# Causal attention in an audio tower: mask and router on parts of TensorE's array, and two copies in another order

### Which function is being tuned?

```python
h = h + _L0_attn_ref(_layernorm(h, axis=-1), ...)      # second stage
...
scores = jnp.einsum('bhqd,bhkd->bhqk', q_c, k_c) * scale
scores = jnp.where(allowed[None, None], scores, -jnp.inf)
attn = jax.nn.softmax(scores, axis=-1)
chunks.append(jnp.einsum('bhqk,bhkd->bhqd', attn, v_c))
...
return y @ Wo + bo
...
logits = xf @ router_w.T                               # xf: the rows of layernorm(h) after the second stage
```

### What was edited?

The mask matmul of each bank, 128 rows by 128, becomes sixteen matmuls on 32x32 parts of the array: the mask is block-wise identity times mask, so that part (g, c) writes 32 query rows c of bank g. The mask is laid out for this on the host. It is issued by a function of its own, ahead of the scores.

The router no longer accumulates four matmuls of 128 rows into one. Each of the four writes its partial product, transposed, to 32 partitions of bank 5 (the router's eight columns are padded to 32); VectorE copies these 128x128 values out as `parts`; one more matmul between mask and scores adds the four parts into bank 6, and ScalarE copies the logits out. The weighing now waits for VectorE's copy of the parts.

On VectorE the maxima move ahead of the low half of y and of the norm of h2. On ScalarE the exponentials of the last group of heads move into the next iteration, behind the copy of xn and ahead of the copy of v.

```diff
-            for g in range(NG):
-                last = nc.scalar.copy(mask_16[:, g, :], mask_f[:])
-            last.then_inc(consts_16, 1)
+            nc.scalar.copy(mask_16[:], mask_f[:]).then_inc(consts_16, 1)
...
+            def take_logits(t):
+                act.wait_ge(logits_full, t + 1)
+                nc.scalar.copy(logits[:, bass.ds(t * NE, NE)], bank[6][:, P:P + NE]).then_inc(logits_taken, 1)
+
+            def exps(t, groups):
+                for g in groups:
...
             def iteration(i, new, mid, routed, next_norm):
-                if new:
-                    take_v(i)
                 if routed:
                     take_xn2_T(i - 3)
                 if mid:
+                    exps(i - 1, (3,))
+                if new:
+                    take_v(i)
+                if mid:
                     take_probs_T(i - 1)
                     take_recip_T(i - 1)
                 if new:
                     take_qT_kT(i)
                 if next_norm:
                     xT_high(i + 1)
+                if routed:
+                    take_logits(i - 3)
                 if mid:
                     y_high(i - 1)
                 if new:
-                    exps(i)
+                    exps(i, (0, 1, 2))
...
-            def take_logits(t):
-                dve.wait_ge(logits_full, t + 1)
-                nc.vector.tensor_copy(logits[:, bass.ds(t * NE, NE)], bank[5][:, PAIR:PAIR + NE]).then_inc(logits_taken, 1)
+            def take_parts(t):
+                dve.wait_ge(parts_full, t + 1)
+                nc.vector.tensor_copy(parts[:], bank[5][:, PAIR:PAIR + P]).then_inc(parts_taken, 1)
...
-                    take_logits(i - 3)
+                    take_parts(i - 3)
                 if mid:
                     scale_y(i - 1)
                 if next_norm:
                     xT_low(i + 1)
+                if new:
+                    maxima(i)
                 if mid:
                     y_low(i - 1)
                 if late:
                     norm_h2(i - 2)
-                if new:
-                    maxima(i)
...
-            def scores(t):
+            def mask(t):
                 if not known(t) or t > 0:
                     pe.wait_ge(pT_taken, 4 * t)
-                for g in range(NG):
-                    nc.tensor.matmul(bank[g][:], ident_16[:], mask_16[:].rearrange("p g k -> p (g k)"), start=True, stop=False)
+                    pe.sem_inc(pe_held, 1)
+                for c in range(4):
+                    for g in range(NG):
+                        r, q = slice(HD * g, HD * g + HD), slice(HD * c, HD * c + HD)
+                        nc.tensor.matmul(bank[g][q, :], ident_16[r, r], mask_16[r, c].unsqueeze(1).to_broadcast([HD, 4, P]), start=True, stop=False)
+
+            def scores(t):
                 pe.wait_ge(qT_taken, t + 1)
...
-                    pe.wait_ge(logits_taken, t - 1)
+                    pe.wait_ge(parts_taken, t - 1)
...
+                    pe.wait_ge(parts_taken, t)
+                for kt in range(KT):
+                    last = nc.tensor.matmul(bank[5][kt * HD:(kt + 1) * HD, PAIR:PAIR + P], router_sb[:, kt], xn2_T[:, kt], start=True, stop=True)
+                last.then_inc(parts_full, 1)
+
+            def add_parts(t, new):
+                pe.wait_ge(parts_taken, t + 1)
+                if new:
+                    pe.wait_ge(kT_taken, t + 4)
+                else:
+                    pe.wait_ge(h2_done, min(t + 2, NTILE))
                     pe.wait_ge(logits_taken, t)
-                for kt in range(KT):
-                    last = nc.tensor.matmul(bank[5][:, PAIR:PAIR + NE], xn2_T[:, kt], router_sb[:, kt], start=kt == 0, stop=kt == KT - 1)
-                last.then_inc(logits_full, 1)
+                nc.tensor.matmul(bank[6][:, P:P + NE], parts[:], part_sum[:], start=True, stop=True).then_inc(logits_full, 1)
...
+                    mask(i)
+                if routed:
+                    add_parts(i - 3, new)
...
-        "mask": f(np.where(p[None, :] <= p[:, None], 0.0, -1e30)),
+        "mask": f(np.tile(np.where(p[None, :] <= p[:, None], 0.0, -1e30).reshape(4, HD, P).transpose(1, 0, 2), (4, 1, 1))),
+        "part_sum": f(np.eye(HD)[p % HD][:, :NE]),
```

More of the change, by code:

```diff
@@ L483, in causal_attention @@
         wo_hi, wo_lo = sb("wo_hi", [P, KT, D], F32R), sb("wo_lo", [P, KT, D], F32R)
-        ident, mask_f, cos_sb, sin_sb, bq_sb, bk_sb, bv_sb, router_sb = (small[n] for n in ("ident", "mask", "cos", "sin", "bq", "bk", "bv_col", "router"))
+        ident, mask_f, cos_sb, sin_sb, bq_sb, bk_sb, bv_sb, router_sb, part_sum = (small[n] for n in ("ident", "mask", "cos", "sin", "bq", "bk", "bv_col", "router", "part_sum"))
         ident_16 = sb("ident_16", [P, P], BF16)
-        mask_16 = sb("mask_16", [P, NG, P], BF16)
+        mask_16 = sb("mask_16", [P, 4, P], BF16)
         minus_half = sb("minus_half", [P, 1])
@@ L505, in causal_attention @@
         xn2_T = sb("xn2_T", [P, KT, P])
+        parts = sb("parts", [P, P])
         zeroed, consts_16 = sem("zeroed"), sem("consts_16")
@@ L523, in causal_attention @@
         xn2_T_full, xn2_T_taken = sem("xn2_T_full"), sem("xn2_T_taken")
+        parts_full, parts_taken = sem("parts_full"), sem("parts_taken")
         logits_full, logits_taken = sem("logits_full"), sem("logits_taken")
-        dve_held, pool_held = sem("dve_held"), sem("pool_held")
+        dve_held, pool_held, pe_held = sem("dve_held"), sem("pool_held"), sem("pe_held")
         known = lambda t: isinstance(t, int)
@@ L650, in take_qT_kT @@
                 nc.scalar.copy(kT[:], bank[6][:, 0:P]).then_inc(kT_taken, 1)
-            def exps(t):
-                for g in range(NG):
+            def take_logits(t):
[3 more added lines that the diff above has]
+                for g in groups:
                     act.wait_ge(max_done, 4 * t + g + 1)
@@ L678, in iteration @@
             def iteration(i, new, mid, routed, next_norm):
+                if routed:
+                    take_xn2_T(i - 3)
+                if mid:
+                    exps(i - 1, (3,))
                 if new:
                     take_v(i)
-                if routed:
-                    take_xn2_T(i - 3)
                 if mid:
@@ L924, in project_out @@
                 pe.wait_ge(y_lo_done, t + 1)
+                if not known(t) or t > 1:
+                    pe.wait_ge(logits_taken, t - 1)
                 if known(t) and t == NTILE - 1:
@@ L1394, in shape_constants @@
     }
-SMALL = {"ident": [P, P], "mask": [P, P], "cos": [P, HD], "sin": [P, HD], "bq": [P, D], "bk": [P, P], "bv_col": [P, 1], "bo": [P, D], "router": [P, KT, NE]}
+SMALL = {"ident": [P, P], "mask": [P, 4, P], "part_sum": [P, NE], "cos": [P, HD], "sin": [P, HD], "bq": [P, D], "bk": [P, P], "bv_col": [P, 1], "bo": [P, D], "router": [P, KT, HD]}
 TABLES = {"before": [P, P], "expert_m8": [P, NE], "expert_low": [P, NE, NE], "rows_full": [P, NTILE], "part_1": [P, 1], "part_pad": [P, 1],
@@ L1479, in laid_out @@
         "bo": repeated(L0_attn_bo),
-        "router": by_rows(L0_ffn_router_w.T),
+        "router": by_rows(np.pad(np.asarray(L0_ffn_router_w).T, ((0, 0), (0, HD - NE)))),
         "w12": c(w12.reshape(NTILE, P, D)),
```

### What did one profiled run look like?

One profiled execution on the slowest core, in us unless ns is written; L12 is line 12 of the kernel. 1 busy time (PEld: TensorE's weight loads), 2 busy tenths in 40 slices (PEclk: granted clock), 3 DMA queues, 4 the chain that ended last, 5 costly groups with the idle time before them and its releaser, 6 DMA issues. The chain is left out here.

```text
span 1502.6 us, 32075 instructions
## 1 busy us (share of the span) xinstructions
PE 1374.6 (91%) x10161; PEld 1074.2 (71%) x10162; DVE 809.6 (54%) x1574; ACT 775.6 (52%) x2986; POOL 612.3 (41%) x736
## 2 busy tenths in 40 slices
PE   6999999999998389999999999983689999999995
PEld 6988988898897268787877777762456666666663
DVE  5455445545545267777777777747333333333332
ACT  6666676766765067777777777751122222222221
POOL 1244544444456223232323232314545555555553
PEclk9999999999998699999999999985699999999998
DMA  7232332333233321212121221119755555555554
GB/s 266 64 106 84 127 113 95 102 129 105 91 123 101 129 109 57 84 59 81 63 77 64 76 69 70 70 49 282 194 111 94 95 89 95 89 93 97 86 94 60
DMA packets 73099, 151.69 MB, mean 101 GB/s; under 512 B 13424, under 2 KB 15088, under 8 KB 72688
## 3 DMA queue, kind: packets, MB, share of 16 engines
q0 software_dynamic: 32256, 79.78, 23.4%
q1 hardware_dynamic: 40816, 71.56, 14.6%
HBM read 81.81 MB, written 69.50 MB: 101 GB/s over the span
## 5 line engine op out<-in xcount | busy, mean ns | idle before, releaser
L657 ACT ACTIVATE b_probs<-b_bank,b_neg_max 128x128 f32<-128x128 f32 x512 | 179.3, 404 | 61.2 <-DVE b_neg_max L758 61.2
L246 ACT ACTIVATE a_probs<-a_bank,a_neg_max 128x64 f32<-128x64 f32 x512 | 152.7, 406 | 77.1 <-DVE a_neg_max L328 77.1
L1330 PE MATMUL d_bank<-halves,d_xg_T_hi 128*128 x576 | 188.3, 408 | 2.3 <-DVE d_xg_T_lo L1254 2.3
L1154 POOL DMA_INDIRECT out<-d_y,d_idx_out x72 | 116.0, 1611 | 146.0 <-DMA out<-d_y,d_idx_out 121.7
L584 POOL TENSOR_TENSOR b_rstd<-b_var,b_minus_half 128x1 f32<-128x1 f32 x64 | 35.0, 548 | 326.4 <-DVE b_var L717 323.7
L380 PE MATMUL a_bank<-a_x_hi,wqkv_hi 128*128 128x256 f32 x512 | 145.7, 285 | 12.5 <-DVE wqkv_lo L287 10.0
L1346 PE MATMUL d_bank<-weights_arena,d_hidden_T 128*128 x288 | 141.7, 614 | 10.9 <-issue 8.7
L380 PE MATMUL a_bank<-a_x_lo,wqkv_hi 128*128 128x256 f32 x512 | 145.4, 284 | 0.0
L380 PE MATMUL a_bank<-a_x_hi,wqkv_lo 128*128 128x256 f32 x512 | 145.3, 284 | 0.0
L246 ACT ACTIVATION_READ_ACCUMULATOR a_probs<-a_bank,a_neg_max 128x1 f32 x512 | 138.6, 300 | 0.0
L239 ACT ACTIVATE a_k_blk<-a_bank,a_bqk_sb 32x256 f32<-32x256 f32 x256 | 119.3, 466 | 33.1 <-PE a_bank L380 29.9
(11 more groups left out here) (198 smaller groups left out, 3515.1 us busy)
## 6 DMA issues: line engine op xcount, KB each, us to landing
halves<-halves_dram POOLq DMA_DIRECT2D x16, 1024.0 KB, 13.8
a_x_raw<-x_pairs SPq DMA_DIRECT2D x16, 512.0 KB, 4.2
weights_arena<-w POOLq DMA_DIRECT2D x32, 256.0 KB, 3.3
h_dram<-h_out SPq DMA_DIRECT2D x32, 256.0 KB, 2.0
h1b_dram<-a_h1b SPq DMA_DIRECT2D x32, 256.0 KB, 4.1
halves_dram<-chunk_hi POOLq DMA_DIRECT2D x32, 256.0 KB, 2.3
halves_dram<-chunk_lo POOLq DMA_DIRECT2D x32, 256.0 KB, 2.9
next_h<-h_dram SPq DMA_DIRECT2D x32, 256.0 KB, 2.8
```

What stands on the lines that cost most here:

```text
L246: last = nc.scalar.activation(probs[a][:, h, :], bank[2 * a + i][:, (h % 8) * SEG:(h % 8 + 1) * SEG], ACT.Exp, bias=neg_max[a][:, h:h + 1] ...
L657: last = nc.scalar.activation(probs[:, g, j, :], bank[g][:, j * P:(j + 1) * P], ACT.Exp, bias=neg_max[:, h:h + 1], accum_out=sums[:, h:h + 1])
L1154: pool.indirect_dma_start(out_dram, bass.IndirectOffsetOnAxis(idx_out[par][:, 0:1], 0), y[par][:], None, compute_op=ALU.add).then_inc(adde ...
L1330: last = nc.tensor.matmul(bank[2 + par][:], x[:, kt], w, start=n == 0, stop=n == 3 * KT - 1)
```

### How fast was the old version?

| what | value |
|---|---|
| median of 3 runs | 1504.84 us (1504.16 to 1509.91) |
| the profiled execution's own time, and its span | 1504.12 us, 1502.6 us |
| busy in 600 to 980 us (causal stage): PE, VectorE, ScalarE, GpSimd | 380.00, 292.01, 272.78, 104.14 us |
| granted TensorE clock in that stretch | 1.00 |
| one tile: from one mask (782.51) to the next (797.45) | 14.94 us |
| in that stretch ScalarE waited for: maxima, transposed probabilities | 48.8 us, 42.6 us in 26 waits each |
| in that stretch VectorE waited for: weighed values, exponentials | 33.8 us in 26 waits, 21.5 us in 25 |

### What was predicted before the run?

The prediction took VectorE's chain up to the copy ahead of the weighing as the bound, TensorE's shorter branch turning into waiting. A tile grows about 0.2 us, 29 times 6 us, giving 1511 us, range 1494 to 1522.

### Did it help?

Run time stayed within half a per cent, up by 0.40%.

The changed kernel takes 1511.80 us, median of 8 runs (1508.12 to 1514.64), against 1504.74 us for the kernel before in the same runs: a ratio of 1.0040, 95% interval 1.0026 to 1.0054. It is 7 us, or 0.4%, slower.

The account below looks back on a forecast made before the run.

Parts of the forecast that it names:

- Shorter work on TensorE: Branch over ScalarE and TensorE: shorter mask and router and no wait for xn make it roughly 1 us shorter per tile.
- The wait of 0.37 us ahead of the router: TensorE's idle time before the router: it goes, because the copy of xn is out of the way.
- The mask estimated at 0.55 us: TensorE ahead of the scores: the mask holds it about 0.96 us before, an estimated 0.55 in sixteen tiles.
- the added matmul at 0.24: TensorE's matmul adding the router's parts: a quarter of the old router, 0.24 us, beside about 0.35 for the router.
- Maxima 0.63 us earlier: VectorE: scores end about 0.2 us earlier, so the maxima start near 784.45 instead of 785.08, 0.63 us earlier.
- What follows 0.3 to 0.5 us later: VectorE behind the maxima: q, k, sine product, rotation, residual, statistics, up to the copy, start about 0.3 to 0.5 us later.
- The slack ahead of the rotation: Before VectorE's rotation: slack of about 0.2 us takes some of the delay; the wider copy adds 0.1.
- The sum: Whole loop: a tile grows by about 0.2 us, 29 times, 6 us in all.
- The chances: Whole kernel: faster by over 0.5% 0.20, within 0.5% 0.37, slower by over 0.5% 0.43.
- The rival, a tile set by the shorter branch: Mask tiles take 0.3 us, VectorE's chain gains on GpSimd: 0.5 us less per tile, 1490 us; faster by over 0.5%: 0.20.

Follow-up runs that it names:

- the second set of runs: The changed kernel run once more, unaltered, against the kernel before beside it: 1504.92 us against 1500.21 us, ratio 1.0027.

### Why was the prediction right?

The forecast was 1511 us: TensorE's part of the loop gets shorter, but the chain of VectorE's steps that ends with the copy out of bank 5, for which the weighing of the values waits, gets about 0.2 us longer in every tile. The main cause of the measured 1511.80 us is that chain. The maxima, moved ahead, now wait 0.46 us for the scores, and 1.13 us of VectorE's work that used to come before them (the low half of y and the norm) follows them inside the chain, so TensorE stands still for 0.99 us ahead of the weighing where it stood for 0.17.

The numbers that show it: moving the maxima alone in the kernel before made it 1516.0 us against 1503.4. With the new mask and router and ScalarE's old order, the kernel took 1509.1 us with the maxima ahead and 1503.0 us with them put back. And when nothing but the copy of the router's parts was moved out of the end of the chain, with the same work on every engine, a tile fell from 15.30 to 14.25 us and the kernel took 1481.5 us.

That holds for the whole time. Of the 0.37 us by which a tile of the loop grew, 0.16 came with the new mask and router alone, which gave it back at the ends of the stage; with these in place the maxima brought 0.15 and ScalarE's order 0.06. In the kernel before, the maxima alone had brought 0.46.

Point by point:

- Shorter work on TensorE: the forecast had the branch over TensorE and ScalarE about 1 us shorter. Once the copy was out of the way, the tile fell only 0.68 us below the 14.93 us of before. The wait of 0.37 us ahead of the router, counted as saved, is the term that failed: 0.36 us of standstill are still there, now without a named cause. The other terms came out near: from the transposition of x to the scores, with the mask and the added matmul between them, TensorE took 1.27 us (788.51 to 789.78) instead of 1.45 (782.02 to 783.47), and from the router to the transposed probabilities 0.36 us (798.51 to 798.87) instead of 0.91 (792.19 to 793.10).
- The mask estimated at 0.55 us, the added matmul at 0.24: they took 0.36 us (789.10 to 789.46) and 0.32 us (789.46 to 789.78). The sum, 0.68, is near the 0.79 of the forecast, and the scores came 0.18 us earlier, as forecast (0.2).
- Maxima 0.63 us earlier: counted from the weighing, 3.46 us (787.51 to 790.97) instead of 4.06 (781.02 to 785.08), so 0.60 us.
- What follows 0.3 to 0.5 us later: q starts 6.98 us after the weighing instead of 6.66, 0.32 us later. That is 1.13 us less the 0.60, and less 0.21 of slack that lay between maxima and q (2.60 us from start to start before, 3.52 less 1.13 after). Only the low half of y had run while the scores were being made; the norm, at 784.62, started as they ended (783.47 and 1.17).
- The slack ahead of the rotation: the step that was mis-sized. 0.2 us were to be absorbed there, but GpSimd's sine product grew from 2.02 to 2.26 us, and the rotation started 0.47 us later (11.88 us after the weighing instead of 11.41). From there to the end of the copy VectorE took 3.28 us instead of 3.37, though the copy itself grew from 0.17 to 0.28 us; the rotation was shorter, 1.12 us instead of 1.22.
- The sum: 0.2 us per tile was forecast, 0.37 was measured. Over 27 tiles that is 9.9 us, not 6. The forecast left out the ends of the stage, where the changed lists gave back 6.6 us in one profile (5.3 us of it in the last tiles). The two misses cancel in part, so the total is nearer than its terms: that it came within 1 us is luck, and the second set of runs gave +4.7 us instead of +7.1.
- The chances: the forecast gave 0.43 to slower by over 0.5% and 0.37 to within 0.5%. The measured 0.4% is in the second, and so was the forecast's own 1511 us.
- The rival, a tile set by the shorter branch: it needed VectorE's chain to shorten. It did not by itself; with the parts copied earlier the weighing no longer waited for the chain, and the kernel was 21.9 us faster than before. Whether an early copy would help the kernel before was not run; there ScalarE's last copy of the transposed probabilities ended at 795.82, within 0.02 us of VectorE's copy, so it would have held the weighing almost as long.
- Not settled: the first profile has 4.8 us outside the causal stage; they were absent when the same kernel ran again, and then the median was 4.7 us above before, not 7.1. What made them in that execution was not found. Why the ends of the stage became shorter was not tried either; they are shorter by 3.8 to 6.6 us in every kernel with the new mask and router, and by 1.0 us with the maxima moved alone.

### What carries over to other kernels?

When an engine that works through a fixed list waits for data, ask what it could do in that time: a step put ahead of others to start a consumer sooner can make the engine idle until its data come, and then everything behind it moves back. Before a saving on one engine is booked, add up the other engine's list to the place where both meet again, and look there for the small copy that frees a buffer: here it fitted into an earlier gap, and behind long work that it did not need it cost 1.05 us per tile.

### What did the runs show of the hardware?

GpSimd's sine product and VectorE's norm of the next tile took different times, depending on which of them started first. The view of one tile before and after, and the lengths (shortest, median and longest in ns, over 600 to 980 us) of the product's halves:

```profile
790.20 2.02 POOL L590 TENSOR_TENSOR b_rope_s<-b_qk,small_sin 128x320 f32<-128x320 f32 x2
791.69 0.82 DVE L721 TENSOR_SCALAR b_xn<-next_h,b_mv,b_rstd 128x512 f32<-128x512 f32 x1
L590 POOL TENSOR_TENSOR b_rope_s<-b_qk,small_sin x50: 867/1034/1199, 611.0 to 970.6; 128x320 f32<-128x320 f32 x50
```

```profile
797.01 2.26 POOL L592 TENSOR_TENSOR b_rope_s<-b_qk,small_sin 128x320 f32<-128x320 f32 x2
798.10 0.45 DVE L729 TENSOR_SCALAR b_xn<-next_h,b_mv,b_rstd 128x512 f32<-128x512 f32 x1
L592 POOL TENSOR_TENSOR b_rope_s<-b_qk,small_sin x49: 1101/1117/1205, 599.3 to 966.5; 128x320 f32<-128x320 f32 x49
```

The first half took about 1.19 us in both. The same norm took 0.82 us where it started 0.3 us into GpSimd's second half of the sine product (which then took 0.87 us), and 0.45 us where it started just ahead of that half, which then took 1.12 us. So moving a list by a few tenths changed which of the two was held up. The Trainium skill (GPSIMD Engine Reference, the table of Specifications) says that GpSimd's interfaces to SBUF are shared with VectorE and that instructions of VectorE with two SBUF inputs or in a two-port mode contend with it. The trace agrees as far as these lengths go; in which mode the norm ran, no row shows.

Sixteen mask matmuls on 32x32 parts took 0.43 us where four on the whole array took 1.03 us. The weight loader stood still for 0.17 us ahead of them and 0.23 us behind them; in the kernel before it stood still for 0.42 us behind the whole-array mask, ahead of the scores:

```profile
789.10 0.14 PEld L894 LDWEIGHTS b_bank<-b_mask,b_ident 32*32 32x32 bf16 x16 [0.17 <-issue]
789.46 0.30 PEld L971 LDWEIGHTS b_bank<-small_part_sum,b_parts 128*128 128x128 f32 x2 [0.23 <-issue]
789.78 0.98 PEld L902 LDWEIGHTS b_bank<-b_kT,b_qT 32*128 32x128 f32 x32
```

```profile
783.47 0.98 PEld L889 LDWEIGHTS b_bank<-b_kT,b_qT 32*128 32x128 f32 x32 [0.42 <-issue]
```

With the 0.36 us ahead of the router's column groups, each of these gaps stands where the part of the array that is used changes, but not every change has one: the scores after, behind the added matmul of 8 columns, show none. The Trainium skill (TensorEngine Tiling (Array Packing), Key Properties) says that a change of the tiling mode drains TensorE. These gaps agree with that; no run tells the drain from other causes.
